# Attention units turned in pairs through three banks, with a ring of four and values in batches of four key tiles

## What was changed

Scores, masks and turns go in pairs: behind each odd unit u the scores and masks of u+3 and u+4 are made, up to unit 50; from there the old order holds. The ring has a fourth buffer, placed in `xs`, where the raw projections had been; the masks of units 2 and 3 are made at the start. Turned halves go round three banks (4, 5 and 7) instead of two, the transposed row sums among them, and each half waits for the copy of the half that last used its bank; ScalarE's copies of second halves have a semaphore of their own. A turn waits for its own exponential. The row sums are turned behind unit 5 of a group, and ScalarE copies them ahead of the exponential of unit 7. Values come four key tiles behind units 3 and 7 of a group. The last projection is cut into three parts, behind units 1, 3 and 5, and its bank is 6.

```diff
@@ -49,7 +49,7 @@
 WARM = 7
 REWARM = 2
 SUMS, COLS = 6, 7
-PV_BATCH = 2
+PV_BATCH = 4
 LAST = GROUPS - 1
 
 OUT_TILES = ((0, 2), (2, 4), (4, 6), (6, 7), (7, 8))
@@ -60,7 +60,7 @@
 
 TURN_AT = 6
 PARTS = 3
-NRING = 3
+NRING = 4
 NORM_AT = 1
 ACT_TILES = ((2, 3), (T - 1,))
 ADJ = 2
@@ -99,7 +99,7 @@
 INDEX = {name: i for i, name in enumerate(JOBS)}
 
 
-LATE = {("qk", 0, 3): SUMS, ("qk", 1, 3): COLS}
+LATE = {("qk", 0, 3): SUMS, ("qk", 1, 3): SUMS}
 RAW = (("qk", 1, 2), ("qk", 0, 3), ("qk", 1, 3))
 FIRST_BANK = -(len(JOBS) - len(LATE)) % RING
 
@@ -119,10 +119,59 @@
     return CUT.index(name) + 1
 
 
+def scores_behind(u):
+
+    if u < RING_END:
+        return (u + 3, u + 4) if u % 2 else ()
+    return (u + 3,) if RING_END < u < UNITS - 3 else ()
+
+
+def masks_behind(u):
+
+    return scores_behind(u) if u < RING_END else ()
+
+
 def act_copies_second(u):
 
     g, r = divmod(u, UPG)
     return r == HPG - 1
+
+
+def copied_by_act(end):
+
+    return sum(act_copies_second(u) for u in range(end))
+
+
+TURN_BANKS = (4, 5, COLS)
+RING_END = (LAST - 1) * UPG + 2
+SUMS_AT = 5
+
+
+def turned_pieces():
+
+    pieces = []
+    for u in range(UNITS):
+        g, r = divmod(u, UPG)
+        pieces += [("a", u), ("b", u)]
+        if u < RING_END and g >= 1 and r == SUMS_AT:
+            pieces.append(("sum", g - 1))
+    return pieces
+
+
+PIECES = turned_pieces()
+
+
+def piece_bank(piece):
+
+    kind, n = piece
+    i = PIECES.index(piece)
+    return TURN_BANKS[i % 3] if i < PIECES.index(("a", RING_END)) else TURN_BANKS[kind == "b"]
+
+
+def piece_in_front(piece, to):
+
+    found = [p for p in PIECES[:PIECES.index(piece)] if piece_bank(p) == to]
+    return found[-1] if found else None
 
 
 def unit(u):
@@ -216,6 +265,9 @@
         v0 = (v0h, v0l)
 
 
+        ring = [nr[:, k] for k in range(NRING - 1)] + [xs[:, 0:N // D].rearrange("p t d -> p (t d)")]
+
+
         x1Tah = A0[:].rearrange("p k c d -> p (k c d)").rearrange("p (c n) -> p c n", c=C)
         x1T = ((x1Tah, x1Tal[:]), (x1Tb[:, 0], x1Tb[:, 1]))
 
@@ -353,6 +406,10 @@
                 for r, src in enumerate((qhi, qhi, qlo)):
                     sp.dma_start(QS[r * HD:(r + 1) * HD, g % 2, j, :],
                                  src[j * HD:(j + 1) * HD, hg, q0:q0 + GQ]).then_inc(qs_in[g % 2][j], 16)
+
+        def sums_bank(g):
+
+            return piece_bank(("sum", g)) if ("sum", g) in PIECES else COLS
 
         def raw_home(name):
 
@@ -704,6 +761,18 @@
                                           stop=(k == 1 and c == C - 1))
                     last.then_inc(bank_filled, 1)
 
+            def project_last(part):
+
+                name = ("qk", 1, 3)
+                if part == 0:
+                    pe.wait_ge(raw_v, 1)
+                steps = [(k, c, r) for k in range(2) for c in range(C) for r in range(2 - k)]
+                for k, c, r in steps[2 * part:2 * part + 2]:
+                    last = mm(PS[:, bank(name)], w1[:, 0, r, c, P:2 * P], x1T[1][k][:, c, :],
+                              start=(k == c == r == 0), stop=(k == 1 and c == C - 1))
+                if part == 2:
+                    last.then_inc(bank_filled, 1)
+
             def values(h, pairs):
 
                 for p in pairs:
@@ -753,16 +822,38 @@
                               start=True, stop=True)
                 last.then_inc(scores, 1)
 
+            def wait_second_copies(end):
+
+                by_act = copied_by_act(end)
+                pe.wait_ge(pt_b, 1 + end - by_act)
+                if by_act:
+                    pe.wait_ge(pt_c, by_act)
+
+            def wait_copied(piece):
+
+                if piece is None:
+                    return
+                kind, n = piece
+                if kind == "sum":
+                    pe.wait_ge(rT_ready, 1 + n + 1)
+                elif kind == "a":
+                    pe.wait_ge(pt_a, 1 + n + 1)
+                elif act_copies_second(n):
+                    pe.wait_ge(pt_c, copied_by_act(n + 1))
+                else:
+                    pe.wait_ge(pt_b, 1 + n + 1 - copied_by_act(n + 1))
+
             def turn(u):
 
-                if u == 0:
-                    pe.wait_ge(probs, 1)
-                for k, (free, turned) in enumerate(((pt_a, turned_a), (pt_b, turned_b))):
-                    pe.wait_ge(free, 1 + u)
+                if u <= RING_END:
+                    pe.wait_ge(probs, u + 1)
+                for k, (kind, turned) in enumerate((("a", turned_a), ("b", turned_b))):
+                    to = piece_bank((kind, u))
+                    wait_copied(piece_in_front((kind, u), to))
                     for i in range(TH):
                         t = k * TH + i
-                        last = nc.tensor.transpose(PS[:, 4 + k, i * P:(i + 1) * P],
-                                                   nr[:, u % NRING, t * P:(t + 1) * P], ident[:])
+                        last = nc.tensor.transpose(PS[:, to, i * P:(i + 1) * P],
+                                                   ring[u % NRING][:, t * P:(t + 1) * P], ident[:])
                     last.then_inc(turned, 1)
 
             def outputs(g, t):
@@ -803,9 +896,13 @@
             def turn_rowsums(g):
 
                 pe.wait_ge(rexp_ready, g + 1)
-                pe.wait_ge(rT_ready, 1 + g)
+                to = sums_bank(g)
+                if ("sum", g) in PIECES:
+                    wait_copied(piece_in_front(("sum", g), to))
+                else:
+                    pe.wait_ge(rT_ready, 1 + g)
                 for qi in range(QT):
-                    last = nc.tensor.transpose(PS[:, COLS, qi * P:(qi + 1) * P],
+                    last = nc.tensor.transpose(PS[:, to, qi * P:(qi + 1) * P],
                                                rexp[:, qi].rearrange("p j d -> p (j d)"), ident[:])
                 last.then_inc(rT_filled, 1)
 
@@ -824,6 +921,7 @@
                 whole = n < 3
                 if n == 0:
                     pe.wait_ge(wo_cut, 2)
+                    wait_copied(piece_in_front(("a", RING_END), COLS))
 
                 pe.wait_ge(o_cut, GROUPS // 2 + n + 1 if whole else GROUPS // 2)
                 for i, t in enumerate(range(*OUT_TILES[n])):
@@ -846,22 +944,23 @@
             score(1)
             project_qk(0, (3,))
             score(2)
+            score(3)
             wait_drained(("v1", 1, 1))
             pe.wait_ge(raw_a, 1)
             for u in range(UNITS):
                 g, r = divmod(u, UPG)
                 turn(u)
+                if u < RING_END and r == SUMS_AT and g >= 1:
+                    turn_rowsums(g - 1)
                 if g >= LAST - 1 and r == 2:
                     project_out(g - LAST + 1)
 
-                if u + 3 < UNITS:
-                    score(u + 3)
-                if u == 0:
-                    project_qk(1, (3,))
-                if g >= 1 and r == (3 if g == LAST else 4):
-                    if g >= LAST - 1:
-
-                        pe.wait_ge(wo_drained, 1 + g - LAST + 2)
+                for n in scores_behind(u):
+                    score(n)
+                if u in (1, 3, 5):
+                    project_last(u // 2)
+                if g >= LAST - 1 and r == (3 if g == LAST else 4):
+                    pe.wait_ge(wo_drained, 1 + g - LAST + 2)
                     turn_rowsums(g - 1)
                 if 1 <= g < LAST and r % PV_BATCH == PV_BATCH - 1:
                     for t in range(r + 1 - PV_BATCH, r + 1):
@@ -989,14 +1088,14 @@
             def exps(u):
 
                 act.wait_ge(masked, u + 1)
-                act.activation(nr[:, u % NRING], nr[:, u % NRING], ACT.Exp, bias=least[:, u:u + 1],
+                act.activation(ring[u % NRING], ring[u % NRING], ACT.Exp, bias=least[:, u:u + 1],
                                scale=-1.0, accum_out=rowsum[:, u:u + 1]).then_inc(probs, 1)
 
             def rowsums_out(g):
 
                 act.wait_ge(rT_filled, 1 + g + 1)
                 act.wait_ge(o_ready, 1 + g)
-                act.activation(rT, PS[:, COLS, 0:GQ], ACT.Copy).then_inc(rT_ready, 1)
+                act.activation(rT, PS[:, sums_bank(g), 0:GQ], ACT.Copy).then_inc(rT_ready, 1)
 
             def last_rowsums_out(qi):
 
@@ -1191,7 +1294,7 @@
                     dve.wait_ge(turned_b, u - NRING + 1)
                 alone(dve, scores, 1 + u + 1)
                 k = 2 * (u % 2)
-                v.tensor_tensor_reduce(out=nr[:, u % NRING], in0=PS[:, k:k + 2].rearrange("p k n -> p (k n)"),
+                v.tensor_tensor_reduce(out=ring[u % NRING], in0=PS[:, k:k + 2].rearrange("p k n -> p (k n)"),
                                        in1=negmask[:, q0 // P + qi], scale=1.0, scalar=3.0e38,
                                        op0=ALU.add, op1=ALU.min,
                                        accum_out=least[:, u:u + 1]).then_inc(masked, 1)
@@ -1263,12 +1366,14 @@
             mask_scores(1)
             v.tensor_scalar(raw_home(("qk", 0, 3))[0], fill_wait(("qk", 0, 3)), bqc[:, 1:2], None, ALU.add) \
```

(31 more changed lines are left out.)

## The program it belongs to

```python
# layer 0: rel = (adj.T * (x Wq0^T)(x Wk0^T)^T), each row divided by its norm, times x Wv0^T
x = layernorm(x + layer0(x, adj))
# layer 1
q = (x @ Wq + bq).reshape(b, n, H, HD)      # k and v alike
scores = einsum('bqhd,bkhd->bhqk', q, k) / sqrt(HD)
scores = scores + (1.0 - adj)[None, None] * -1e9
attn = softmax(scores, axis=-1)
out = einsum('bhqk,bkhd->bqhd', attn, v).reshape(b, n, d)
x = layernorm(x + out @ Wo + bo)
```

## Where the time went without the edit

| | before |
|---|---|
| time, median of 3 runs | 230.52 us (230.44 to 232.08) |
| profiled execution | 229.46 us |
| its span on the slowest core | 227.5 us |
| TensorE busy | 219.4 us (96%) |
| VectorE busy | 173.9 us (76%) |
| ScalarE busy | 157.8 us (69%) |
| GpSimd busy | 77.5 us (34%) |
| granted clock of the cores | 0.993 to 0.997 |
| chain that ended last, share of TensorE | 90% |

### Its profile

One profiled execution on the slowest core, in us unless ns is written; L12 is line 12 of the kernel. 1 busy time (PEld: TensorE's weight loads), 2 busy tenths in 40 slices (PEclk: granted clock), 3 DMA queues, 4 the chain that ended last, 5 costly groups with the idle time before them and its releaser, 6 DMA issues.

```text
span 227.5 us, 4743 instructions; the slowest of 8 cores (225.9 to 227.5 us)
## 1 busy us (share of the span) xinstructions
PE 219.4 (96%) x1804; PEld 170.9 (75%) x1804; DVE 173.9 (76%) x320; ACT 157.8 (69%) x279; POOL 77.5 (34%) x97
## 2 busy tenths in 40 slices
PE   7999999999999999999999999999999999999991
PEld 6798889988999888676676766767677677666770
DVE  0478990689626769999889898898998889986864
ACT  2555893076920428999989889889889887976600
POOL 8100681089414906035131220310310310570362
PEclk9999999999999999999999999999999999999998
DMA  5897891000044252861110020110100200010012
GB/s 141 204 275 244 286 301 32 0 1 0 17 103 101 62 127 53 204 138 49 31 42 10 20 53 3 39 33 0 50 24 7 53 12 0 3 46 3 0 49 94
DMA packets 14214, 16.56 MB, mean 73 GB/s; under 512 B 2928, under 2 KB 10608, under 8 KB 14192
## 3 DMA queue, kind: packets, MB, share of 16 engines
q1 hardware_dynamic: 14000, 16.00, 25.9%
q10 hardware_dynamic: 192, 0.26, 0.5%
HBM read 8.39 MB, written 1.05 MB: 41 GB/s over the span
## 4 chain that ended last, share of the span: by engine, by line
PE 90%; ACT 4%; DVE 2%; DMA 2%; issue 0%; POOLq 0%; SPq 0%; POOL 0%; DVEq 0%
PE PS L764 26%; PE PS L585 24%; PE PS L778 12%; PE PS L751 12%; PE PS L702 4%; PE PS L621 3%; ACT nr L992 3%; PE PS L638 2%; PE PS L798 2%; DMA pt<-in_L_gnn_Wk 2%; PE PS L598 1%; ACT pt L1024 1%; PE PS L685 1%; PE PS L663 1%; PE PS L808 1%; DVE x L1140 1%
## 5 line engine op out<-in xcount | busy, mean ns | idle before, releaser
L1194 DVE CUSTOM_DVE_ANT_0 nr<-PS,negmask 128x1024 f32<-128x1024 f32 x64 | 77.9, 1218 | 4.3 <-PE PS L751 3.0
L992 ACT ACTIVATE nr<-nr,least 128x1024 f32<-128x1024 f32 x64 | 73.5, 1148 | 7.7 <-DVE least L1194 7.1
L764 PEld LDWEIGHTS PS<-ident,nr 128*128 128x128 f32 x512 | 54.9, 140 | 22.8 <-issue 11.9
L764 PE MATMUL PS<-ident,nr 128*128 128x128 f32 x512 | 70.7, 279 | 0.7 <-ACT pt L1024 0.5
L1279 DVE COPY pt<-PS 128x512 f32<-128x512 f32 x56 | 38.6, 689 | 10.7 <-PE PS L764 10.3
L1024 ACT ACTIVATE pt<-PS 128x512 f32<-128x512 f32 x64 | 38.0, 594 | 12.0 <-PE PS L764 11.2
L751 PE MATMUL PS<-KS,QS 128*128 128x512 f32 x128 | 45.2, 434 | 0.1
L518 POOL TENSOR_TENSOR rrow<-rowsum,minus 128x8 f32<-128x8 f32 (+1 forms) x8 | 12.5, 1563 | 58.9 <-ACT nr L992 58.9
L778 PE MATMUL PS<-pt,vs 128*32 128x256 f32 x448 | 30.2, 385 | 0.0
L585 PE MATMUL PS<-v0h,rel 128*128 128x256 f32 x128 | 23.8, 284 | 0.0
L778 PEld LDWEIGHTS PS<-pt,vs 128*32 128x32 f32 x448 | 11.6, 109 | 15.0 <-issue 10.0
(11 more groups left out here) (114 smaller groups left out, 267.8 us busy)
## 6 DMA issues: line engine op xcount, KB each, us to landing
negmask<-in_adj SPq DMA_DIRECT2D x4, 1024.0 KB, 12.9
KS<-k SPq DMA_DIRECT2D x16, 128.0 KB
QS<-QO SPq DMA_DIRECT2D x48, 32.0 KB, 1.9
KS<-k SPq DMA_DIRECT2D x20, 64.0 KB, 2.0
xTin<-in_xT SPq DMA_DIRECT2D x4, 256.0 KB, 5.3
xs<-in_x SPq DMA_DIRECT2D x1, 1024.0 KB, 13.5
QS<-qlo SPq DMA_DIRECT2D x24, 32.0 KB, 1.9
out<-x SPq DMA_DIRECT2D x3, 256.0 KB, 2.2
```

The costliest lines, as they stand in the source:

```text
L764: last = nc.tensor.transpose(PS[:, 4 + k, i * P:(i + 1) * P], nr[:, u % NRING, t * P:(t + 1) * P], ident[:])
L992: act.activation(nr[:, u % NRING], nr[:, u % NRING], ACT.Exp, bias=least[:, u:u + 1], scale=-1.0, accum_out=rowsum[:, u:u + 1]).then_inc(p ...
L1194: v.tensor_tensor_reduce(out=nr[:, u % NRING], in0=PS[:, k:k + 2].rearrange("p k n -> p (k n)"), in1=negmask[:, q0 // P + qi], scale=1.0, ...
```

## Measured

Change in run time: +0.85%.

The changed kernel takes 232.16 us (231.52 to 233.06, 5 runs) against 230.52 us before: ratio 1.0085, with a 95% interval of 1.0056 to 1.0114. The change made it slower by 1.6 us. One execution of the first experiment, 246.25 us with a granted clock of 0.873 on two cores, was in a slower state of the chip and is left out of its median.

What follows compares the result with a forecast made beforehand. TensorE was taken to set the pace, if ScalarE could feed it; 16.1 us a group against 15.9, less one to three us won back over five groups and the start, netted near nothing: 229.4 us, range 225.5 to 232.5.

Steps and rivals of the forecast that it cites:

- ScalarE's chain of work takes what the third PSUM bank for turned tiles gives: ScalarE's copies and exponentials before each fourth turn: 3.96 us from the first turn's start, making 16.1 us a group against 15.9.
- Values in batches of four and a quicker start win back one to three microseconds: TensorE's values run a little under 2.00 us and first units skip one long projection: one to three us won back.
- A switch between turns, scores and values is worth about 0.1 us: On TensorE, halving switches at roughly 0.1 us each would bring four units from 7.86 to 7.3 to 7.5 us.
- The way to slower that was named: ScalarE, held off during the values, pays its chain in full every quad: 234 us; slower by over 1% had chance 0.24.
- its late mask: A VectorE mask coming late in the slower case, claimed to add 0.3 us in each of ten quads.

Runs made afterwards that it cites:

- the first experiment: The changed kernel with values put back to two key tiles at a time, all else as changed: 229.14 us against 229.59 for the kernel before, ratio 0.9979.

## Looking back

### Why the prediction was wrong

A unit is one head's scores for 128 queries, its turn their transposition on TensorE; eight units are a group, and the values (probabilities times v) run on TensorE between turns.

The main cause of the measured outcome is the batch of four key tiles of values. With batches of two put back and all else kept, the kernel took 229.14 us against 229.59 before (ratio 0.9979); with batches of four alone put into the kernel before, 235.93 us against 229.60. The mechanism is the order of work on ScalarE: an exponential whose masked scores were ready stood behind a copy that could come only behind the batch, ScalarE idled for 1.44 us, and its share of the chain that ended last rose from 4% to 18%. With batches of four kept and one exponential of every four units moved ahead of a copy, so that it ran beside the values, the time was 229.79 us against 229.60 (ratio 1.0002).

The forecast was 229.4 us, a gain of 1.1 us; the outcome was 232.16 us, a loss of 1.6. That this still lies within 225.5 to 232.5 is owed to the width of that range.

- *ScalarE's chain of work takes what the third PSUM bank for turned tiles gives.* Right in the mechanism, too small in size. The forecast was that the fourth turn of four units can't start before two copies and two exponentials behind the first, 3.96 us, which leads to 7.9 us for four units, 8.2 for the four with the row sums and 16.1 us a group, 0.2 more than before. The changed kernel has 8.02, 8.23 and 16.25 us, against 15.84 before, 0.41 more: the wait is 4.09 us (155.72 - 151.63 in its chain of waits), and the turn behind it takes 1.14 us in place of 0.97.
- *Values in batches of four and a quicker start win back one to three microseconds.* This is the step that failed: nothing was won back. Without it the same sum gives a loss of about 1 us (0.2 us in each of five groups), of the right sign. The batch does run quicker, 1.86 us instead of twice 1.00, but the 0.14 us are eaten in the same four units, by the turn that was held. The start, counted from unit 0 on one core, was 0.27 us ahead at unit 8 and 0.03 us behind at unit 16, when the first group of values, begun two units later than before, was done.
- *A switch between turns, scores and values is worth about 0.1 us, so that TensorE alone would need 7.3 to 7.5 us for four units.* Too hopeful. The two turns that the 0.1 us was read from differ by 0.05 us. With pairs and batches of two, TensorE fills the chain without a gap and a pair costs 3.86 us, against 3.93 with units one by one: 7.72 us for four units instead of 7.86, and about 7.6 us, an estimate, with the 0.14 us of the longer batch. No run here shows TensorE unheld with that batch; with the exponential moved ahead it took 7.83 and 7.98 us for four units, short waits and the row sums of the second four included. With the row sums, whose turn takes 0.37 us in place of 0.22, the group with batches of two is 15.89 us, as before. There was hardly anything for the pairs to gain while TensorE set the pace.
- *The end was left out of the sum.* From unit 48 to 56, where units go one by one again, the changed kernel takes 17.59 us against 17.24 before, and 16.77 us with batches of two put back in that stretch alone. In the changed kernel VectorE's masks, copies and statistics hold TensorE there while no values fill the gap.
- *The way to slower that was named* (ScalarE pays its chain in full) is the one that came, without its late mask, at 0.4 us a group and not with 234 us (4.85 us on top of the forecast 229.4 us, not of the 230.5 us measured before): the four groups from unit 16 to 48 lost 1.56 us on one core, out of 1.93 from unit 0 to unit 63.

With all three of pairs, third bank and ring of four the batch costs less than without them (0.85% against 2.8%). Open stays how much of that each brings: they were not tried apart.

### What to carry to other kernels

Filler work on the pacing engine belongs spread between the units, not collected behind several: in this kernel the long batch left the engines that feed TensorE idle (ScalarE for 1.44 us), and the stretch that followed ran at the latency of their in-order work. If a batch has to be long, put an instruction whose input is already there ahead of the one that waits for the batch to end, but only where the batch runs: begun eight units earlier, where there were no values yet, the same move gave 233.19 us instead of 229.79. And count the switches before saving them: with TensorE's chain unbroken, going from five stretches to three in two units gave 0.07 us in 3.93.

### What was not expected

- Moving the turn of the row sums to two units later took the changed kernel from 1.0085 to 1.025 of the kernel before (235.84 us): in a rotation of three banks, the bank that a piece inherits, and the engine that empties it, decided more than the piece's own time. The four units with the sums took 8.90 us instead of 8.23, though ScalarE's part had become shorter.
- Batches of four alone, put into the kernel before, cost 2.8%, though every engine has the same instructions. TensorE then shows 16.53 us busy of 16.90 in a steady group, against 15.85 of 15.85 before: part of its short waits counts as busy, as the ends of matmuls are modelled.
- With the exponential moved ahead already before the first values, TensorE stood idle more, and on one core, after 1.83 us of idling, its granted clock was 0.50 for 2.5 us; three cores that kept 1.00 reached unit 16 in 32.65 us from unit 0 and not in 33.90.
